# Who makes the second normalisation: VectorE with Pool's root, or Pool alone, in a gated cross-attention and expert block

**Trace summary.** How to read it: one execution, slowest core, us unless ns; L and a number is a source line. 1 busy time by engine, 2 the same in 40 slices (tenths; PEclk the granted TensorE clock), 3 DMA queues, 4 the chain that set the end, 5 groups by cost and what they waited for, 6 DMA issues and landing times.

```text
span 189.5 us, 3563 instructions
## 1 busy us (share of the span) xinstructions
PE 167.4 (88%) x1320; PEld 147.3 (78%) x1320; DVE 156.5 (83%) x346; ACT 98.9 (52%) x180; POOL 69.7 (37%) x126
## 2 busy tenths in 40 slices
PE   5689955879959899998699999997999989999893
PEld 5578945778839789997599789986897877778781
DVE  1369999928799999999896999988979999838951
ACT  2079867547567717845575447561753467320310
POOL 7637489988889207801301048201010100101000
PEclk9999998589999999999999999999999999999999
DMA  5997003230010001000010001000010010001002
GB/s 207 275 351 277 16 25 133 102 131 6 18 41 0 0 3 55 0 3 0 0 49 12 0 0 55 3 0 0 3 57 0 2 55 3 3 0 55 0 0 111
DMA packets 5376, 9.72 MB, mean 51 GB/s; under 512 B 992, under 2 KB 1248, under 8 KB 5232
## 3 DMA queue, kind: packets, MB, share of 16 engines
q1 hardware_dynamic: 4496, 8.07, 12.3%
q10 hardware_dynamic: 864, 1.44, 2.0%
HBM read 7.41 MB, written 2.10 MB: 50 GB/s over the span
## 4 chain that ended last, share of the span: by engine, by line
PE 47%; DVE 35%; ACT 5%; DMA 5%; issue 4%; POOL 2%; ACTq 1%; POOLq 0%; DVEq 0%
PE ps_m L231 7%; PE ps_m L232 7%; PE ps_m L233 7%; DMA wq<-in_wqT 5%; PE ps_t L1062 5%; DVE probs L707 4%; DVE q_both L656 4%; DVE smax L697 4%; PE ps_t L1002 4%; PE ps_m L1077 3%; PE ps_s L231 3%; PE ps_s L233 2%; PE ps_s L232 2%; DVE x L776 2%; DVE stats L783 2%
## 5 line engine op out<-in xcount | busy, mean ns | idle before, releaser
L445 ACT ACTIVATE probs<-probs 128x512 f32<-128x512 f32 x32 | 20.1, 633 | 26.8 <-DVE probs L707 26.7
L298 POOL TENSOR_SCALAR veps<-mv 128x1 f32<-128x1 f32 (+1 forms) x12 | 2.7, 226 | 68.9 <-DVE mv L784 56.2
L1044 PE MATMUL ps_s<-kb_hi,q_both 128*128 128x256 f32 x64 | 18.2, 312 | 6.0 <-DVE probs L707 6.0
L707 DVE TENSOR_TENSOR probs<-ps_s,smax 128x512 f32<-128x512 f32 x32 | 21.9, 686 | 0.7
L697 DVE TENSOR_REDUCE smax<-ps_s 128x8 f32<-128x512 f32 x32 | 21.6, 674 | 0.0
L717 DVE TENSOR_REDUCE den<-probs 128x8 f32<-128x512 f32 x32 | 20.5, 676 | 0.9 <-ACT wk L458 0.8
L231 PE MATMUL ps_m<-aw_hi,x2T_hi 128*128 128x288 f32 x56 | 17.3, 309 | 1.3 <-DVE x2T_lo L656 1.3
L1044 PEld LDWEIGHTS ps_s<-kb_hi,q_both 128*128 128x128 f32 x64 | 12.3, 192 | 7.7 <-DVE probs L707 7.1
L1045 PE MATMUL ps_s<-kb_lo,q_mask 128*128 128x256 f32 x64 | 16.6, 287 | 0.0
L233 PE MATMUL ps_m<-aw_hi,x2T_lo 128*128 128x288 f32 x56 | 16.6, 296 | 0.0
L1062 PE MATMUL ps_t<-ident,probs 128*128 128x128 f32 x100 | 14.9, 281 | 1.8 <-ACT probs L445 1.0
(11 more groups left out here) (177 smaller groups left out, 515.1 us busy)
## 6 DMA issues: line engine op xcount, KB each, us to landing
out_x<-x SPq DMA_DIRECT2D x8, 256.0 KB, 2.0
x<-in_x SPq DMA_DIRECT2D x3, 512.0 KB, 12.8
w_raw<-in_woT SPq DMA_DIRECT2D x1, 1024.0 KB, 12.0
w_raw<-in_aT SPq DMA_DIRECT2D x4, 256.0 KB, 3.0
w_raw<-in_bT SPq DMA_DIRECT2D x4, 256.0 KB, 3.0
wq<-in_wqT SPq DMA_DIRECT2D x2, 256.0 KB, 8.3
wq<-in_wqT ACTq DMA_DIRECT2D x2, 256.0 KB, 9.1
x<-in_x SPq DMA_DIRECT2D x1, 256.0 KB, 3.0
```

The lines of the kernel that those rows point to most:

```text
L445: act.activation(view, view, ACT.Exp).then_inc(exp_done, 1)
L707: dve.tensor_tensor(bank_probs(t, j).rearrange("p g (h s) -> p g h s", s=CT), score_bank[j][:].rearrange("p (g h s) -> p g h s", g=2, s=CT ...
L1044: pe.matmul(to, q_both[:, c, g2, cols], kh, start=True, stop=False)
```

**Starting point.**

| | before |
|---|---|
| time, median of 3 runs | 189.71 us (189.16 to 190.21) |
| the profiled execution's own time | 191.18 us |
| its span in the trace | 189.5 us |
| granted TensorE clock, mean | 0.981 |
| TensorE busy | 167.4 us (88%) |
| VectorE busy | 156.5 us (83%) |
| ScalarE busy | 98.9 us (52%) |
| Pool busy | 69.7 us (37%) |
| share of the chain that ended last | PE 47%, DVE 35%, ACT 5%, DMA 5%, issue 4%, POOL 2% |

**Task.**

```python
def _layernorm(x, axis=-1, eps=1e-05):
    m = jnp.mean(x, axis=axis, keepdims=True)
    v = jnp.var(x, axis=axis, keepdims=True)
    return (x - m) / jnp.sqrt(v + eps)

def _L0_ffn_ref(x, A_w, B_w, Wq_w, keys):
    scores = (x @ Wq_w.T) @ keys.T                       # 64 experts
    top_vals, top_idx = jax.lax.top_k(scores, 16)
    gate = ...                                           # softmax of the 16, scattered to 64
    z = (x @ A_w.T).reshape(..., 64, 8)
    return (z * gate[..., None]).reshape(..., 512) @ B_w.T * 2.0

# x (4, 256, 512), ctx_4096 (4, 64, 512), all float32; 32 heads of 16, 8 key groups
x = x + jnp.tanh(g_xattn[0]) * attention(_layernorm(x), ctx_4096, ctx_4096, ..., mask)
x = x + jnp.tanh(g_ffn[0]) * _L0_ffn_ref(_layernorm(x), ...)
```

**Change tried.** Pool makes `xn2` itself: after the root it makes `shift2 = -mean * rstd2` and then `xn2 = x * rstd2 + shift2`, both factors read through pointers to one value per partition. The semaphore `rstd2_ready` goes, and so does `normalise2` on VectorE, with its five places in the order of work. From the second tile on, VectorE waits for the last `xn2` before it overwrites `mv2`.

```diff
@@ -143,6 +143,7 @@
         mv2 = sb("mv2", [P, 2])
         veps2 = sb("veps2", [P, 1])
         rstd2 = sb("rstd2", [P, 1])
+        shift2 = sb("shift2", [P, 1])
         x2T_hi, x2T_lo = sb("x2T_hi", [P, DC, P], f32r)[:], sb("x2T_lo", [P, DC, P], f32r)[:]
         zgT_hi, zgT_lo = sb("zgT_hi", [P, DC, P], f32r)[:], sb("zgT_lo", [P, DC, P], f32r)[:]
         logits = sb("logits", [P, 2, E])
@@ -218,7 +219,7 @@
         pv_ready, rT_ready, rT_done, attn_done = (sem(n) for n in ("pv_ready", "rdenT_ready", "rdenT_done", "attn_done"))
         attn_hi_done, attn_lo_done = sem("attn_hi_done"), sem("attn_lo_done")
         o_ready = sem("o_ready")
-        var2_ready, rstd2_ready, xn2_ready = sem("var2_ready"), sem("rstd2_ready"), sem("xn2_ready")
+        var2_ready, xn2_ready = sem("var2_ready"), sem("xn2_ready")
         x2T_ready, x2T_hi_done, x2T_lo_done = sem("x2T_ready"), sem("x2T_hi_done"), sem("x2T_lo_done")
         za_ready, zb_ready, top_done, e_exp_done, zg_done = sem("za_ready"), sem("zb_ready"), sem("top_done"), sem("e_exp_done"), sem("zg_done")
         zgT_ready, zgT_hi_done, zgT_lo_done = sem("zgT_ready"), sem("zgT_hi_done"), sem("zgT_lo_done")
@@ -327,6 +328,14 @@
                                                   k_hi[:, 4 * c2:4 * c2 + 4, 0, :].bitcast(f32), head_of_four[:, hh:hh + 1],
                                                   0.0, ALU.mult, ALU.add), kb_done, HG * c2 + hh + 1)
 
+            def normalise2(t):
+                pool.wait_ge(var2_ready, t + 1)
+                then(inv_sqrt(rstd2[:], veps2[:], mv2[:, 1:2]))
+                then(pool.tensor_scalar(shift2[:], mv2[:, 0:1], rstd2[:], -1.0, ALU.mult, ALU.mult))
+                if t:
+                    pool.wait_ge(x2T_ready, t)
+                pool.tensor_scalar(xn2, x[:, t, :], rstd2[:], shift2[:], ALU.mult, ALU.add).then_inc(xn2_ready, 1)
+
             def keys(b):
 
                 pool.wait_ge(s_ready, SB * TB * b)
@@ -387,8 +396,7 @@
                     values(b + 1)
                 if s % TB == 0 and b + 2 < B:
                     rstd_batch(b + 2)
-                pool.wait_ge(var2_ready, s + 1)
-                signal(inv_sqrt(rstd2[:], veps2[:], mv2[:, 1:2]), rstd2_ready, s + 1)
+                normalise2(s)
                 if s == 0:
                     split_weight(bw_hi, bw_lo, bw_in_s, 2)
 
@@ -781,14 +789,9 @@
             def stats_of_residual(t):
                 dve.wait_ge(dve_step, x2_step[0])
                 then(dve.bn_stats(stats2[:], x[:, t, :]))
+                if t:
+                    dve.wait_ge(xn2_ready, t)
                 dve.bn_aggr(mv2[:], stats2[:]).then_inc(var2_ready, 1)
-
-            def normalise2(t):
-                dve.wait_ge(rstd2_ready, t + 1)
-                if t:
-                    dve.wait_ge(x2T_ready, t)
-                dve.tensor_scalar(xn2, x[:, t, :], mv2[:, 0:1], rstd2[:], ALU.subtract, ALU.mult) \
-                    .then_inc(xn2_ready, 1)
 
             def tokens2_T(t):
                 dve.wait_ge(x2T_hi_done, t + 1)
@@ -910,11 +913,7 @@
                     take_off(s + 2, 0)
                     if s:
                         stats_of_residual(s)
-                    else:
-                        normalise2(s)
                     row_max(s + 2, 1)
-                    if s:
-                        normalise2(s)
                     take_off(s + 2, 1)
                     if s == 0:
                         tokens2_T(s)
@@ -972,13 +970,11 @@
             residual(t)
             stats_of_residual(t)
             attention(t + 1)
-            normalise2(t)
             attention_lo(t + 1)
             tokens2_T(t)
             residual(t + 1)
             stats_of_residual(t + 1)
             result(t - 1)
-            normalise2(t + 1)
             router(t)
             for h in range(2):
                 last_half("x2T", x2T_hi, x2T_lo, h, h + 1)
```

**Outcome.** Run time went up by 1.9%.

| | before | after |
|---|---|---|
| time, median | 189.96 us (189.16 to 190.95, 4 runs) | 193.65 us (193.03 to 193.84, 4 runs) |
| ratio to before, 95% interval | | 1.0186 (1.0131 to 1.0242), some 3.5 us |
| profiled execution, its span | 191.18 us, 189.5 us | 193.84 us, 191.9 us |
| VectorE busy | 156.5 us | 153.1 us |
| Pool busy | 69.7 us | 78.5 us |

The account below looks back on a forecast made before the run. The prediction took one serial path to bound the time: VectorE's statistics, Pool's root, xn2, TensorE's transposes. Later xn2 adds 1.4 us on tiles 2, 4, 6 and 0.4 on odd tiles, minus 0.4 for VectorE: 191.1 us, between 189.9 and 192.0.

Parts of the forecast that it names:

- The direction and the path: Serial path of VectorE statistics, Pool root, xn2, TensorE transposes: xn2 comes later, TensorE waits; chance 0.65 slower by over 0.5%.
- The size of the delay: From the root's end to xn2: 1.0 to 1.15 us, where it was 0.58, so 0.4 to 0.55 us later.
- its nearest kin: Pool's similar instruction at 90.39, whose 0.19 us was taken as the time of the new shift.
- the upper bound: Upper end of the 0.62 to 0.77 us forecast for Pool's 128x512 multiply and add.
- 0.1 us each for tiles 1, 3, 5 and 7, and nothing for tile 0: TensorE's transposes on these tiles: small added delay, as tile 1's xn2 would end some 0.15 us after their earlier start.
- The even tiles 2 and 4: TensorE already waited on tiles 2, 6 and 4, so delay passes in full: 3 x 0.48 = 1.4 us.
- The credit for VectorE, 0.4 us: VectorE gains 0.55 us a tile but next needs the later transposed tile's high half; credited 0.4 us over the kernel.
- The strongest way to a faster kernel: VectorE's freed time on tiles 2, 4, 5 speeds score banks and exponentials: -1.1 us, about 188.6; faster by over 0.5%: chance 0.07.

**Why the prediction was wrong.**

**The direction and the path were right.** The prediction said that the normalised tile would come later, because Pool needs a shift and a large pass behind its root (the addition and the power), and that TensorE would pass the delay on. The main cause of the loss is this delay on the path from the statistics to the transposes, and most of it is the small shift. With the shift instruction taken out of the changed kernel and the mean read in its place, which makes the output wrong and leaves the other instructions as they are, the ratio to the kernel before fell from 1.0186 to 1.0028, 3.0 of the 3.5 us. Some 0.5 us of that belong to an overlap on tile 6 told below; the shift with its gap, 0.37 us on each of eight tiles, is worth 2.5 us. With the large pass kept on VectorE and the same delay made by two small Pool instructions, the ratio was 1.0275.

**The size of the delay was short.** It was put at 0.4 to 0.55 us a tile and taken as 0.48. Measured is 0.65 from the root's end on tile 2: the shift took 0.26 us and not the 0.19 of its nearest kin, the gaps were 0.10 and 0.11 us and not 0.09, and the large pass took 0.76, the upper bound.

**The step that failed is "0.1 us each for tiles 1, 3, 5 and 7, and nothing for tile 0".** The prediction compared the end of the late tile, near 72.9, with the start of tile 1's transposes before, 72.73. But where the transposes of tiles 1, 3 and 5 wait for the tile, they start 0.14 to 0.15 us behind its end, in each of the seven kernels in which the tile came later than before. So the slack on tile 1 was not the 0.31 us between the tile's end and the transposes, but 0.16. A tile that comes 0.63 us later, counted from the root's start, brings the transposes 0.47 us later, and from one root to the next tiles 1 and 3 took 0.47 and 0.48 us more. This holds for other delays too: with the shift added to the kernel before and the pass left on VectorE, tile 1 came 0.36 us later and cost 0.19 us; with the shift left out of the changed kernel it came 0.30 us later and cost 0.16. With tiles 5, 7 and 0 (0.20, 0.28 and 0.37 us) the five tiles cost 1.8 us where 0.4 was forecast. Beyond the slack, more delay is paid in full: a kernel in which Pool's pass took 2.08 us was longer than the changed one by 1.00 us on nearly every tile, for 0.98 us of delay.

**Tile 6 had a term that was not in the sum.** On it VectorE's `attn_lo`, a subtraction with both inputs in SBUF, began 0.1 us before Pool's pass, which took 1.23 us and not 0.76. With VectorE's instruction made to wait, the pass took 0.76 us and TensorE waited 0.92 us instead of 1.39. The tile cost 1.05 us where 0.48 was forecast, and 0.58 with the two held apart. The Trainium skill, SBUF — State Buffer, section Who interferes with whom, states this contention for two SBUF inputs, and that the order of issue decides who is held. The trace agrees both ways, since with Pool first it was `attn_lo` that took 1.05 us instead of 0.69.

**The even tiles 2 and 4 came out near the forecast by luck.** Forecast 0.48 us each, measured 0.37 and 0.47. But the transposes there came 0.65 us later and not 0.48, and 0.28 and 0.18 us were made up before the next root. In the kernel with the same delay and the pass on VectorE, these tiles cost 0.62 and 0.65 us, so what was made up came with taking VectorE out of the path. Two errors offset each other.

**The credit for VectorE, 0.4 us, was too small.** The prediction said that VectorE would next wait for the high part of the same tile. It did, 9.5 us in total instead of 2.3. Its pass as such is worth almost nothing: put back in the changed kernel, it cost what it held up on Pool (0.27 to 0.30 us on three tiles) and little else. What is left is that VectorE no longer stands in its order until Pool is done, 7.6 us in total in the kernel with the same delay. Of two kernels whose tile comes equally late, the one with the pass on Pool beat the one with the pass on VectorE by 1.7 us (ratio 1.0186 against 1.0275, with intervals that just overlap; 1.4 us from root to root). At a smaller delay it did by 1.6 us (1.0028 against 1.0112; 2.1 us from root to root), of which up to 0.5 us may come from the delay, 0.30 us against 0.36 on each of eight tiles. Some 0.7 us of both root-to-root differences lie on tile 0 alone. So the gain is some 1.4 to 1.7 us. The delay without it cost 5.2 us where 1.8 was forecast, and outweighed it. The strongest way to a faster kernel wanted 2.5 us from the freed VectorE, and it gave less than that.

**The sum.** Forecast 1.4 us for tiles 2, 4 and 6, 0.4 for tiles 1, 3, 5 and 7, and 0.4 back. Measured 1.9 us, 1.4 us, and 0.4 us on tile 0, 3.7 us, with VectorE's share already inside. The range ended at 192.0 us, but an error in the delay and one in the slack count on several tiles at once.

Not settled: on tile 5 the transposes came 0.45 us later, as on tiles 1 and 3, and only 0.20 us reached the next root. How much the change costs on tile 0 alone can't be read well, as Pool's earlier work holds its root there and the granted clock behind it was 0.91 against 1.00 before. With the clock at 1.00, in the kernel with tile 6's passes held apart, that tile cost 0.27 us and not 0.37.

**What to carry to other kernels.**

Price a delay on a serial path against the slack of each place where it is used, then ask what one more tenth would cost: beyond the slack it was paid at nearly every place here, and a 128x1 instruction of 0.26 us on the path cost more (2.5 us) than the 128x512 pass moved to another engine (0.5 us). Measure the slack against a run in which the consumer does wait, as it may start some time behind the producer's end even then. The pass taken off VectorE gave almost nothing back, as VectorE next waited for the result of that same work; the wait taken out of its program order did. Before a form is moved to Pool, time that very form there.

**What the runs showed of the hardware that was not expected.**

- Pool's 128x512 float32 pass with two pointers took 0.76 us as multiply and add and 2.08 us as subtract and multiply; VectorE took 0.55 us for both, and 0.80 to 0.95 us on tile 0, where it ran beside Pool's weight split.
- A 128x1 multiply with a pointer took Pool 0.26 us, a 128x1 power 0.56 us, and each dependent instruction behind another started 0.08 to 0.11 us after its end.
- Pool and VectorE hold each other up: Pool's 0.76 us pass became 1.23 us beside a VectorE subtraction with two SBUF inputs, its 0.26 us shift became 0.54 us beside a VectorE 128x512 `tensor_scalar` from SBUF to SBUF, and VectorE's 0.69 us subtraction became 1.05 us when Pool's pass had started first. Beside VectorE's passes that read PSUM, Pool's pass stayed at 0.76 us.
- Where the normalised tile came later than in the kernel before, TensorE's transposes started 0.05 or 0.06 us behind its end on tiles 0, 2, 4 and 6, and 0.14 or 0.15 us behind it on tiles 1, 3 and 5.
